# Routing of a 128-expert feed-forward partly moved into the attention before it, with token ranks accumulated on TensorE

## The edit

For tiles 0 to 3 the turned `H` (its copy in ScalarE), the router's product and the choice of experts are done in the attention's turn for tile 5, the ranks and slots of the first choice in the turn for tile 6, and the four scatters in the turn for tile 7, on GpSimd ahead of that tile's reciprocal root. The other half is turned and routed in `routed3`. The ranks are no longer summed by VectorE (`tokens_before` with the tiles' totals): TensorE multiplies the mask of each earlier tile with ones, and accumulates it in PSUM onto the product with the triangular matrix, in bank 0 and 1 for the first choice, 6 and 7 for the second. The mask of the second choice is made for all tiles at once.

```diff
@@ -907,12 +907,18 @@
                     more = () if t >= 4 else range(16 + 4 * t, 20 + 4 * t) if rope else range(8 + 2 * t, 10 + 2 * t)
                     if t + 1 < NT:
                         scores(t + 1)
+                    if not rope and t == 5:
+                        half_turned(0)
                     for n in more[0:1]:
                         unit(n)
                     turn(t)
                     for n in more[1:2] if rope else ():
                         unit(n)
                     context(t)
+                    if not rope and t == 5:
+                        router3(0)
+                    if not rope and t == 6:
+                        first_ranks(0)
                     for n in more[2:3] if rope else more[1:2]:
                         unit(n)
                     if t + 1 < NT:
@@ -1061,21 +1067,61 @@
                 pe.wait_ge(s["attn3_loaded"], 32)
                 value_weights("x3")
 
+            def half_turned(h):
+
+                pe.wait_ge(s["h_ready"], NT * LN["f3"] + 4 * h + 4)
+                for t in range(4 * h, 4 * h + 4):
+                    mm = pe.transpose(PS[:, h, (t % 4) * P:(t % 4 + 1) * P], H[:, t, :], ident)
+                mm.then_inc(s["ht_product"], 1)
+
+            def router3(h):
+
+                pe.wait_ge(s["ht_ready"], 2 * LN["f3"] + h + 1)
+                for t in range(4 * h, 4 * h + 4):
+                    mm = pe.matmul(PS[:, 2 + h, (t % 4) * P:(t % 4 + 1) * P], HT3[:, t, :], W["f3_router"], start=True, stop=True)
+                mm.then_inc(s["routing_logits"], 1)
+
+            def add_past(b, i, past, tiles, first=False, last=False):
+
+                n = tiles.stop - tiles.start
+                return pe.matmul(bank(b)[:, P * tiles.start:P * tiles.stop].rearrange("p (t e) -> p t e", t=n), ones16[:],
+                                 oh[:, i, past:past + 1].broadcast_to([P, n, E3]), start=first, stop=last)
+
+            def add_own(b, i, h):
+
+                return pe.matmul(bank(b), before16[:], oh[:, i, 4 * h:4 * h + 4].rearrange("p t e -> p (t e)"), start=not h and not i, stop=False)
+
+            def first_ranks(h):
+
+                pe.wait_ge(s["e_mask"], h + 1)
+                add_own(h, 0, h)
+                for j in range(3):
+                    mm = add_past(h, 0, 4 * h + j, slice(j + 1, 4), last=j == 2)
+                mm.then_inc(s["e_rank"], 1)
+
+            def second_ranks():
+
+                for past in range(4, NT):
+                    for b in (6, 7):
+                        add_past(b, 0, past, slice(0, 4))
+                pe.wait_ge(s["e_mask"], 3)
+                for h in range(2):
+                    add_own(6 + h, 1, h)
+                    for past in range(4) if h else ():
+                        add_past(7, 1, past, slice(0, 4))
+                    for j in range(3):
+                        mm = add_past(6 + h, 1, 4 * h + j, slice(j + 1, 4), last=j == 2)
+                mm.then_inc(s["e_rank"], 1)
+
             def routed3():
-                rest_of_ht("f3")
-                for t in range(NT):
-                    mm = pe.matmul(PS[:, 2 + t // 4, (t % 4) * P:(t % 4 + 1) * P], HT3[:, t, :], W["f3_router"],
-                                   start=True, stop=True)
-                mm.then_inc(s["routing_logits"], 1)
-
-                for i in range(2):
-                    pe.wait_ge(s["e_mask"], i + 1)
-                    for h in range(2):
-                        m = oh[:, i, 4 * h:4 * h + 4].rearrange("p t e -> p (t e)")
-                        pe.matmul(bank(4 + 2 * i + h), before16[:], m, start=True, stop=True)
-                        mm = pe.matmul(bank(2 * i + h), ones16[:], m, start=True, stop=True)
-                    mm.then_inc(s["e_rank"], 1)
-                pe.wait_ge(s["e_slots"], 2)
+                half_turned(1)
+                router3(1)
+                for past in range(4):
+                    for b in (1, 6, 7):
+                        add_past(b, 0, past, slice(0, 4), first=past == 0)
+                first_ranks(1)
+                second_ranks()
+                pe.wait_ge(s["e_slots"], 3)
 
                 def turn(c):
                     pe.wait_ge(ring_loaded[c], 16 * E2 // RING2 + 16)
@@ -1131,7 +1177,6 @@
             gated_scan()
             layernorm_turn("x3")
             attention64("x3", CT3)
-            layernorm_turn("f3")
             routed3()
 
 
@@ -1149,6 +1194,10 @@
                 act.wait_ge(s["x0_split"], 1)
                 for i in range(3):
                     act.dma_start(zlines[0][3 + i:4 + i], zparts[0:NQ, i, S:2 * S]).then_inc(z_loaded[0], 16)
+
+            def half_of_ht(h):
+                act.wait_ge(s["ht_product"], 2 * LN["f3"] + h + 1)
+                act.activation(HT[:, 512 * h:512 * h + 512], bank(h), ACT.Copy).then_inc(s["ht_ready"], 1)
 
             def layernorm_copy(name, scale=None, bias=None):
                 for h in range(2):
@@ -1378,6 +1427,8 @@
                     turned(t)
                     if t + 1 < NT:
                         exps(t + 1)
+                    if staged and t == 5:
+                        half_of_ht(0)
                     context(t)
                     for n in more[1:2]:
                         unit(n)
@@ -1489,7 +1540,7 @@
             gated_scan()
             layernorm_copy("x3")
             attention64("x3")
-            layernorm_copy("f3")
+            half_of_ht(1)
             routed3()
 
 
@@ -1583,6 +1634,11 @@
                 slots(pool, slot)
                 rstd("f0", NT - 2, 0)
                 rstd("f0", NT - 1, 1)
+
+            def scatter(dst, index, n_rows, done, tiles=range(NT)):
+                for t in tiles:
+                    pool.indirect_dma_start(dst, bass.IndirectOffsetOnAxis(ap=slot_i[:, index, t:t + 1], axis=0), H[:, t, :], None,
+                                            bounds_check=n_rows - 1, oob_is_err=False).then_inc(s[done], 16)
 
             def attention64(name):
                 base, rope = A64[name], name == "a1"
@@ -1613,6 +1669,9 @@
                         add(n)
                     if t + 1 < NT:
                         normalise(t + 1)
+                    if not rope and t == NT - 1:
+                        pool.wait_ge(s["e_slots"], 1)
+                        scatter(slots3, 1, SLOTS3, "e_scattered", range(4))
                     rstd(FOLLOWING[name], t, t % 2)
 
             def experts(name):
@@ -1623,11 +1682,6 @@
                         x = X[:, 4 * h:4 * h + 4]
                         pool.tensor_tensor(x, x, moe_t[:, h], ALU.add).then_inc(s["m_added"], 1)
                     pool.drain()
-
-            def scatter(dst, index, n_rows, done):
-                for t in range(NT):
-                    pool.indirect_dma_start(dst, bass.IndirectOffsetOnAxis(ap=slot_i[:, index, t:t + 1], axis=0), H[:, t, :], None,
-                                            bounds_check=n_rows - 1, oob_is_err=False).then_inc(s[done], 16)
 
             def gather(dst, src, index, n_rows, done):
                 for t in range(NT):
@@ -1647,9 +1701,10 @@
                 gather(got[:, 0], outs2, 0, SLOTS2, gathered)
 
             def routed3():
-                for i in range(2):
-                    pool.wait_ge(s["e_slots"], i + 1)
-                    scatter(slots3, 2 * i + 1, SLOTS3, "e_scattered")
+                pool.wait_ge(s["e_slots"], 2)
+                scatter(slots3, 1, SLOTS3, "e_scattered", range(4, NT))
+                pool.wait_ge(s["e_slots"], 3)
+                scatter(slots3, 3, SLOTS3, "e_scattered")
                 for b in range(BUF3):
                     pool.wait_ge(e_stored[b], 16 * NC // BUF3)
                 gather(got[:, 0], outs3, 0, SLOTS3, [s["c_loaded"]] * (NT // 2))
@@ -2175,6 +2230,10 @@
                     if t + 1 < NT:
                         denominators(t + 1)
                     add(t)
+                    if not rope and t == 5:
+                        first_choices(0)
+                    if not rope and t == 6:
+                        first_slots(0)
                 tile_norm(FOLLOWING[name], NT - 1, 1)
 
             def exps_and_scores(n_e, logits, shift_done, exp_done, exp_count, meanwhile):
@@ -2249,9 +2308,9 @@
             def half_added(j, h):
                 dve.wait_ge(s["m_added"], 2 * MOE_E * (j + 1) + h + 1)
 
-            def slot_indices(valid, rank_, expert, cap, i):
-
-                a, past, b = stat[:, 9], stat[:, 10], stat[:, 11]
+            def slot_indices(valid, rank_, expert, cap, i, tiles=slice(0, NT)):
+
+                a, past, b = (stat[:, 9 + k, tiles] for k in range(3))
                 dve.scalar_tensor_tensor(a, expert, float(cap), rank_, ALU.mult, ALU.add)
                 dve.tensor_scalar(past, rank_, float(cap), float(2 * SLOTS3), ALU.is_ge, ALU.mult)
                 dve.tensor_scalar(valid, rank_, float(cap), None, ALU.is_lt)
@@ -2259,8 +2318,8 @@
                 tt(past, past, a, ALU.add)
```

(60 more changed lines are left out.)

## The program it belongs to

```python
def _L3_ffn_ref(x, wg, we):
    E = 128; D = 128; C = 32
    xt = x.reshape(-1, d)                       # 1024 tokens x 128
    logits = xt @ wg
    gates = jax.nn.softmax(logits, axis=-1)
    e1 = jnp.argmax(gates, axis=-1)
    mask1 = jax.nn.one_hot(e1, E, dtype=logits.dtype)
    logits2 = jnp.where(mask1 > 0, -jnp.inf, logits)
    e2 = jnp.argmax(logits2, axis=-1)
    mask2 = jax.nn.one_hot(e2, E, dtype=logits.dtype)
...
    loc1 = jnp.take_along_axis(jnp.cumsum(mask1, axis=0), e1[:, None], 1)[:, 0].astype(jnp.int32) - 1
    counts1 = mask1.sum(axis=0)
    loc2 = (jnp.take_along_axis(jnp.cumsum(mask2, axis=0), e2[:, None], 1)[:, 0] + counts1[e2]).astype(jnp.int32) - 1
    v1 = (loc1 < C).astype(xt.dtype)
    v2 = (loc2 < C).astype(xt.dtype)
    idx1 = e1.astype(jnp.int32) * C + jnp.minimum(loc1, C - 1)
    idx2 = e2.astype(jnp.int32) * C + jnp.minimum(loc2, C - 1)
    buf = buf.at[idx1].add(xt * v1[:, None])
    buf = buf.at[idx2].add(xt * v2[:, None])
    yb = jnp.einsum('ecd,edf->ecf', buf.reshape(E, C, d), we).reshape(E * C, d)
    y = (g1 * v1)[:, None] * yb[idx1] + (g2 * v2)[:, None] * yb[idx2]
...
x = x + _L3_xattn_ref(_layernorm(x, axis=-1), ctx_1024, ctx_1024, mask, ...)
x = x + _L3_ffn_ref(_layernorm(x, axis=-1), L3_ffn_wg, L3_ffn_we)
```

## Baseline

| | before |
|---|---|
| median of 3 runs (range) | 962.59 us (961.5 to 965.08) |
| profiled execution, its own time | 962.48 us |
| span of its trace | 960.4 us |
| mean granted TensorE clock | 0.862 of full |
| busy: PE, DVE, ACT, POOL | 692.6, 549.0, 328.4, 286.3 us |
| last attention's first tile (scores) to its last residual add | 790.0 to 869.5 us |
| first router product to first scatter issue | 872.7 to 890.7 us |
| 16 scatters, first issue to end of the last | 890.7 to 911.8 us |
| last scatter to the end of the span | 48.6 us |

### Its profile

One profiled execution on the slowest core, in us unless ns is written; L12 is line 12 of the kernel. 1 busy time (PEld: TensorE's weight loads), 2 busy tenths in 40 slices (PEclk: granted clock), 3 DMA queues, 4 the chain that ended last, 5 costly groups with the idle time before them and its releaser, 6 DMA issues.

```text
span 960.4 us, 20092 instructions
## 1 busy us (share of the span) xinstructions
PE 692.6 (72%) x7931; PEld 493.8 (51%) x7947; DVE 549.0 (57%) x1237; ACT 328.4 (34%) x633; POOL 286.3 (30%) x348
## 2 busy tenths in 40 slices
PE   2775589979979999866799577566489478983060
PEld 2653234445658877645456355455379356762040
DVE  6678777765457666479545576477501335455421
ACT  1111456633210233455322465355142326451010
POOL 3221111113436555201145355101120412230606
PEclk9988789999979999979999686588679789998575
DMA  9300000000100000000023000000015420006162
GB/s 339 129 1 1 8 8 7 3 1 26 33 26 1 1 3 2 2 1 1 9 79 129 1 23 1 1 2 1 4 53 182 145 110 2 2 3 218 41 177 66
DMA packets 30797, 44.22 MB, mean 46 GB/s; under 512 B 8848, under 2 KB 22288, under 8 KB 30208
## 3 DMA queue, kind: packets, MB, share of 16 engines
q1 hardware_dynamic: 23744, 36.62, 11.0%
q0 software_dynamic: 1808, 4.07, 1.4%
q10 hardware_dynamic: 5168, 2.46, 0.9%
HBM read 35.11 MB, written 7.60 MB: 44 GB/s over the span
## 4 chain that ended last, share of the span: by engine, by line
issue 42%; PE 26%; POOL 12%; DVE 9%; POOLq 6%; ACT 3%; DMA 2%; DVEq 1%; ACTq 0%
PE PS L827 8%; POOL ln_rstd L1509 3%; POOLq L1625 3%; POOL X L1624 3%; PE PS L835 3%; POOLq L1508 3%; PE PS L892 2%; PE PS L858 2%; POOL hatm L1634 2%; PE PS L999 2%; PE PS L991 2%; PE PS L884 1%; POOL mx L1542 1%; DVE arena L1697 1%; DVE hat L1697 1%
## 5 line engine op out<-in xcount | busy, mean ns | idle before, releaser
L1507 POOL TENSOR_TENSOR ln_var<-ln_mv,eps_col 128x1 f32<-128x1 f32 (+1 forms) x64 | 16.4, 256 | 239.8 <-DVE ln_mv L1704 224.5
L827 PE MATMUL PS<-HT,arena 128*128 128x256 f32 x320 | 81.2, 404 | 1.9 <-ACT HT L1160 1.0
L938 PE MATMUL PS<-HT,wx 128*128 128x512 f32 x160 | 76.6, 604 | 1.6 <-ACT HT L1158 1.6
L1624 POOL TENSOR_TENSOR X<-X,arena 128x512 f32<-128x512 f32 x40 | 50.7, 1268 | 77.8 <-DVE arena L1697 77.7
L827 PEld LDWEIGHTS PS<-HT,arena 128*128 128x128 f32 x320 | 62.3, 201 | 15.3 <-issue 2.9
L1697 DVE TENSOR_TENSOR arena<-arena,PS 128x512 f32<-128x512 f32 x40 | 27.5, 687 | 58.0 <-ACT arena L1391 58.0
L1697 DVE TENSOR_TENSOR hatm<-PS,pack_const 128x512 f32<-128x512 f32 x64 | 41.0, 684 | 30.2 <-PE PS L827 30.2
L946 PEld LDWEIGHTS PS<-wx,arena 128*128 128x128 f32 x320 | 41.8, 193 | 25.9 <-issue 15.6
L1603 POOL TENSOR_TENSOR probs<-probs,rden 128x512 f32<-128x512 f32 x32 | 32.7, 1043 | 65.9 <-DVE rden L2148 65.2
L1391 ACT ACTIVATE arena<-PS 128x512 f32<-128x512 f32 x40 | 23.9, 598 | 76.8 <-PE PS L938 76.8
L396 PE MATMUL PS<-pack_const,H 128*128 128x128 f32 x88 | 18.4, 354 | 42.9 <-DVE H L1709 30.0
(11 more groups left out here) (427 smaller groups left out, 1691.8 us busy)
## 6 DMA issues: line engine op xcount, KB each, us to landing
arena<-in_w SPq DMA_DIRECT2D x16, 512.0 KB, 6.1
arena<-in_w SPq DMA_DIRECT2D x8, 1024.0 KB, 11.4
wx<-in_moe SPq DMA_DIRECT2D x20, 192.0 KB, 2.4
arena<-in_attn SPq DMA_DIRECT2D x1, 3072.0 KB, 16.3
slots<-hat SPq DMA_DIRECT2D x1, 2048.0 KB, 8.7
arena<-in_attn SPq DMA_DIRECT2D x1, 2048.0 KB, 8.2
probs<-slots SPq DMA_DIRECT2D x8, 256.0 KB, 4.3
outs<-hatm ACTq DMA_DIRECT2D x8, 256.0 KB, 3.2
```

The costliest lines, as they stand in the source:

```text
L827: mm = pe.matmul(PS[:, (2 * (n % 2) + i) if rope else n % 4, 256 * c:256 * c + 256], weight[:, f * P:(f + 1) * P], tokens, start=True, sto ...
L938: mm = pe.matmul(bank(2 * h + i), wx[:, p, i], HT[:, 512 * h:512 * h + 512], start=True, stop=True)
L1624: pool.tensor_tensor(x, x, moe_t[:, h], ALU.add).then_inc(s["m_added"], 1)
```

## A guess before measuring

The end was taken as a chain: last residual add, norm, router, VectorE's choices and ranks, GpSimd's scatters. The norm comes 7.4 us later, savings behind it outweigh that, and the second scatters start 3.6 us earlier: 959.0 us, between 955.0 and 963.0.

## On the chip

Faster: a run takes 0.6% less time than it did.

| | before | changed |
|---|---|---|
| median (range), 8 runs each | 962.12 us (957.39 to 966.59) | 957.77 us (954.16 to 959.91) |
| changed over before, 95% interval | | 0.994 (0.991 to 0.9969) |
| profiled execution, its own time | 962.48 us | 957.71 us |
| span of its trace | 960.4 us | 955.9 us |
| mean granted TensorE clock | 0.862 | 0.867 |

The changed kernel is 0.6% faster by the ratio of all its runs, with an interval from 0.3% to 0.9%; the two medians alone lie 4.35 us, 0.45%, apart. The stages ahead of the change drift by some microseconds from one execution to the next, so traces are compared here from one landmark, the residual add of tile 4 in the last attention; nothing of the change runs ahead of it. In the kernel before it started at 845.98 us, in the changed one at 845.76.

A forecast was written before the change was run, and what follows sets the result against it.

The forecast's parts named there:

- the position forecast for the second choice's first scatter: GpSimd, behind the attention: that scatter, taken to start at 900.6 us before, moves 3.6 us earlier, to 897.0 us.
- The attention gets longer: Attention's last turns: TensorE's transposes and router half add 2.6 us, VectorE's four choices before tile 7's maximum 3.0; 5.5 in all.
- The last root behind the scatters: GpSimd, attention's end: issuing four scatters (5.1 us) before the last reciprocal root ends about 1.9 us after it could run.
- What bounds the second choice: GpSimd, behind the attention: the second choice's first scatter starts at 900.6 us, 0.3 us after its slots, and sets the rest.
- The forecast's gain of 3.6 us: Second choice's scatters: start 3.6 us earlier, a mix between 5.9 us at full clock and 1.0 us at half.
- The forecast's savings for the first choice: Behind the last norm: half router and choices save 3.2 us, chain 2.82, sum onto ranks 1.2, half-width ranks 1.2.
- the forecast's mix: TensorE's rank products behind the norm: clock between full and half, as TensorE idles some 4 us before; -3.6 us.
- Its two ends: Second choice's scatters on GpSimd: start near 894.7 us with TensorE's clock full, near 899.6 us at half.
- its half-clock figure: Second choice's scatters on GpSimd: with TensorE at half clock they start 1.0 us earlier, near 899.6 us.
- not about 15: TensorE, ranks behind the norm: about 15 wide products for the second choice, 6 us at clock 0.50, half that at 1.00.

## Review

### Why the prediction was right in the time, and which of its steps missed

The forecast was 959.0 us, 0.3% faster, in a range from 955 to 963; measured were 957.77 us, 0.6% faster (0.3 to 0.9%). Most of the chance had gone to a change within 0.5%, and 0.32 to more than that, where the measured ratio of 0.994 lies; the medians alone, 0.45% apart, would lie within. The time was met in part by luck: the position forecast for the second choice's first scatter, 897.0 us, was met within 0.2 us because misses in the norm, in the work behind it and in what that scatter waits for cancelled.

**The main cause.** The end waits for one gapless row of indirect scatters on GpSimd, 1.28 us from start to start: the load of the slots, with which the experts' part begins, is issued 2.25 us after the last scatter's start, before as after. The change shortens that row from sixteen to twelve. Counted from the same residual add in the attention, the row starts 1.12 us later than before (45.88 against 44.76 us), it has four scatters less (5.1 us), and two slow starts of the row before (0.85 us over 15 equal distances) are not there: 1.12 - 5.1 - 0.85 = -4.8 us, and the last scatter starts 4.84 us earlier. The slow starts are no part of the change: three other kernels with sixteen scatters have rows of 19.3 us, where the row before took 20.08, so the change itself brings about 4.0 us. With the early scatters put back behind the attention, and all the rest of the change kept, the median is 1.4 us under that of the kernel before, with an interval of the ratio that reaches 1.0002, and the last scatter starts 2.08 us later than in the changed kernel though the last norm comes 2.65 us earlier. With the four scatters kept in the attention but behind the last reciprocal root, at the same norm, the kernel took 4.6 us less than that (955.05 against 959.66).

**The attention gets longer (forecast 5.5 us): right mechanism, measured 6.3.** The forecast put TensorE's transposes and router half at 2.6 us and VectorE's choices at 3.0 (5.6 together, written as 5.5). The router half and ScalarE's copy in tile 5's turn cost 2.12 us, and VectorE's four choices ahead of tile 7's maximum 2.54. The term that was missing is TensorE's clock: 16 products of the last output took 3.68 us at a mean granted clock of 0.56 instead of 2.05 us at 1.00, after turns with new waits. That is 1.6 us, and it is no accident of one execution: the four kernels traced with this work in the attention all take 3.63 or 3.68 us there, the three without it 2.05. What in the new waits brings the clock down is not shown. By the Trainium skill, "TensorE: Matmul & The Clock Gate", Part 1, the throttled 1.2 GHz is the default state and activity releases it; the trace shows both levels (0.50 and 1.00), but this fall came after 9.5 us in which TensorE was busy for 6.3.

**The last root behind the scatters (forecast 1.9 us): wrong cause, and 2.6 us.** The forecast saw GpSimd busy with issuing the four scatters. They were all issued before tile 7's statistics were there. What held the root was the drain between its two operations, which waits until GpSimd's own scatters have landed; the fourth took 3.9 us to land, and the three ahead of it 2.2 to 2.4, most likely because five loads of experts' weights begin at that moment. With VectorE adding epsilon, and so no drain, the power operation started at once and the norm came 2.7 us earlier; with the root issued ahead of the scatters the norm came 2.7 us and the last scatter 3.3 us earlier, and the kernel took 955.05 us. By the Trainium skill, "DMA: Bandwidth & Descriptors", section "Anatomy of one DMA — SWDGE (gpsimd) path", such a DMA takes 2.0 us plus its bytes over 436 GB/s, which is an estimate of 2.15 us for 64 KB; unhurried scatters here took 2.2, and beside the weights 3.9. From the last residual add to the last norm there are 4.55 us instead of 1.92. In all the last norm came 8.9 us later, not 7.4.

**What bounds the second choice: misread.** The forecast took the scatter at 900.59 us for the first of the second choice, 0.3 us behind its slots. It was the eighth of the first choice. The slots had been ready for 1.4 us when the second choice's first scatter started, at 901.87, so the row had no gap and its start alone set its end. The forecast's gain of 3.6 us was a move from 900.6 to 897.0 us. The second choice's first scatter did start at 896.81, but it had started at 901.87 before, one place later than the forecast took it, and so the gain is 1.2 us larger: 4.84 us. The new position itself was met by three misses that cancel: the norm came 1.5 us later than forecast, the slots were made 2.8 us sooner behind the norm, and the scatter then stood 1.4 us in GpSimd's row with its slots ready, where the forecast let it start at once.

**Behind the norm: right in kind, too small in size.** The forecast's savings for the first choice were 8.4 us, less what TensorE adds. Half the router, half the choices, no sums over the tiles on VectorE and half-wide ranks bring the first scatter from 19.58 us behind the last norm to 11.77, 7.8 us. For the second choice's slots the forecast's mix comes to 11.0 us (3.6 of gain and 7.4 of later norm) and 13.8 were measured (from 29.3 to 15.5 us behind the norm). Its two ends for that, 894.7 and 899.6 us, do not follow from the terms it names: these give 7.4 - 8.4 = -1.0 us, its half-clock figure, before any product of TensorE is counted. TensorE's products for the second choice are 20, not about 15. The clock was neither full nor half throughout, as the forecast's mix had it: 0.50 until about 885.2 us, 0.99 after.

**Which part of the change earned it.** The trace of the summation on TensorE alone has its last scatter 2.77 us earlier than before, but its time could not be told from the time before (0.999, 0.9967 to 1.0014), and 0.8 of the 2.77 us are the slow starts of the row before. With the work also cut into two halves, and all of it behind the attention, the kernel took 952.88 us beside 961.08 before (ratio 0.9908, 0.9878 to 0.9938), and the last scatter came 9.46 us earlier, 8.7 of them by the row's earlier start: the first half is routed while the last norm is made, its slots are made right behind the choices, and TensorE sums at full clock beside VectorE. Moving the first half into the attention then shortens the row by 5.1 us but starts it 9.79 us later (45.88 against 36.09), a net loss of 4.6 us in the trace. The later start is the longer attention (6.3 us), the root behind the scatters (2.6) and a longer way from the norm to the row (0.85). With the root ahead of the early scatters, the loss is 1.35 us (last scatter at 56.73 against 55.38). So most of what the work in the attention's turns lost in this kernel was the order on GpSimd; the rest is that TensorE had little to spare there (busy for 7.66 of 8.40 us in a turn before), and that VectorE, busy for only 4.95 of them, had to make its choices ahead of an operation that the next tile waited for. The times bear this out only in part: 952.88 and 955.05 us ran on one chip, and their intervals overlap, as do those of 0.9908 and the changed kernel's 0.994.

### What to carry to other kernels

Before work is moved into an earlier stage, count what each turn of that stage has free on every engine it passes, and what comes next in the program order of each: here 5.1 us of scatters were saved for 9.8 us of later start, while cutting the same work in halves where it stood brought the last scatter 9.5 us forward instead of 4.8. When an engine issues equal operations back to back, look at whether the wait in front of one of them is longer than in front of its neighbours before calling its releaser the bound, and count them. On GpSimd, issue what others wait for ahead of indirect DMAs, and put no drain behind them; either brought the last scatter more than 3 us forward here in the trace, while the times alone do not resolve it.

### What the runs showed of the hardware

- A drain on GpSimd behind indirect DMAs lasted until they had landed: the operation after it started 0.3 us after the last landing, after 2.75 us idle; without the drain the same operation started 1.49 us after the issue of a scatter that took 4.0 us to land. Behind eight gathers earlier in the same kernel the operation after the drain started 0.9 us after the last landing.
- The landing time of a 64 KB scatter went from 2.2 to 3.9 us when the weight loads started beside it (2.2 to 4.0 in the kernel without the drain). With both halves behind the attention, the first three scatters ran beside the end of these loads and took 3.7, 3.4 and 3.0 us; from the fourth on, with the loads done, it was 2.2.
- GpSimd is busy for 0.97 us with one indirect scatter of 128 rows, and 1.28 us pass from start to start.
- TensorE's granted clock fell to 0.50 (0.56 over the product's window) within a stage that was at 1.00 in every turn of the kernel before, although TensorE was busy for 5.1 us from 862 to 869 us, and for 1.2 of the 2.5 us up to the product; the gaps between the products there had changed. That cost 1.6 us in 16 products.
